# Four small normalisations of a recurrent convolution kernel, on GpSimd instead of VectorE

## The edit

The four VectorE instructions leave the blocks. GpSimd issues the same operation on the same slices after its power, each behind a signal that the high part of an h was written: of direction 0 step 0, direction 1 step 0, direction 0 step 1 and direction 1 step 1. ScalarE's high parts of x from the second frame and the core wait for these four as well.

```diff
-SECOND_ON_DVE = {(1, 1): (0,), (1, 2): (1,), (2, 0): (2,), (2, 1): (3,)}
+SECOND_ON_POOL = (0, 1, 2, 3)
...
-NORMED_ON_DVE = ((0, 1, 2, 3, 4), (0, 1, 2, 3, 4, 5), images_of(SECOND_ON_DVE), images_of(CORE_ON_DVE))
+NORMED_ON_DVE = ((0, 1, 2, 3, 4), (0, 1, 2, 3, 4, 5), (), images_of(CORE_ON_DVE))
...
             nc.gpsimd.tensor_tensor(out=x_scale[:], in0=gvar[:], in1=minus_half[:], op=ALU.pow) \
                 .then_inc(pow_done, 1)
+            pool.wait_ge(x_factor, 1)
+            for n, b in enumerate(SECOND_ON_POOL):
+                pool.wait_ge(h_hi_done[n % 2], 1 + n // 2)
+                nc.gpsimd.tensor_scalar(second(x_norm[:, b // 2, :, :, b % 2]), second(x32[:, b, :, :]),
+                                        gmean[:, b:b + 1], x_scale[:, b:b + 1],
+                                        ALU.subtract, ALU.mult).then_inc(x_normed_pool, 1)
...
                 act.wait_ge(x_normed_act, normed_until(part_of(cells), NORMED_ON_ACT))
+                if part_of(cells) >= SECOND:
+                    act.wait_ge(x_normed_pool, len(SECOND_ON_POOL))
...
                     for cells in SPLIT_IN_BLOCK.get((t, j), ()):
                         x_lo(cells)
-                    for b in SECOND_ON_DVE.get((t, j), ()):
-                        normalise(b, second)
```

More of the change, by code:

```diff
@@ L232, in build @@
         x_normed_act = sem("x_normed_act")
+        x_normed_pool = sem("x_normed_pool")
         x_hi_done = sem("x_hi_done")
```

## The computation

```python
def _gru_step(x, h, wih, whh):
    gi = x @ wih.T
    gh = h @ whh.T
    ...
    r = jax.nn.sigmoid(ir + hr)
    z = jax.nn.sigmoid(iz + hz)
    n = jnp.tanh(i_n + r * h_n)
    return (1.0 - z) * n + z * h
...
def step(h, xr):
    xi = xr.transpose(0, 2, 1).reshape(b * L, c)
    out = _gru_step(xi, h, wih, whh)
    ctx = out.reshape(b, L, c).transpose(0, 2, 1)
    h_new = jnp.tanh(_conv1d(ctx, cw, cb)).transpose(0, 2, 1).reshape(b * L, c)
    return (h_new, ctx)
...
x = x + conv_1x1(ctx_above, ctx_below, ctx_left) + b_comb   # of the group-normalised x
```

## Baseline

| what | value |
|---|---|
| device time, median of 3 | 341.11 us (340.92 to 341.3) |
| profiled execution: time, span | 341.09 us, 339.3 us |
| TensorE matmul busy | 321.5 us, 95% |
| VectorE busy | 291.5 us, 86% |
| ScalarE busy | 253.9 us, 75% |
| GpSimd busy | 11.0 us, 3%, 24 instructions |
| granted TensorE clock | 1.0 in all stretches |
| low part of a weight unit on VectorE (L670) | 0.60 us at 20.89 us, 0.61 us at 31.39 us |

### Profiler output for the unedited kernel

How to read it: one execution, slowest core, us unless ns; L and a number is a source line. 1 busy time by engine, 2 the same in 40 slices (tenths; PEclk the granted TensorE clock), 3 DMA queues, 4 the chain that set the end, 5 groups by cost and what they waited for, 6 DMA issues and landing times.

```text
span 339.3 us, 7733 instructions
## 1 busy us (share of the span) xinstructions
PE 321.5 (95%) x2723; PEld 261.0 (77%) x2723; DVE 291.5 (86%) x781; ACT 253.9 (75%) x593; POOL 11.0 (3%) x24
## 2 busy tenths in 40 slices
PE   0589999999999999999999999999999999999995
PEld 0237678888888888888888888888888888874443
DVE  1889999999999999999988888889898888894542
ACT  5979899999888887887777777777777777767600
POOL 2540000000000000000000000000000000000000
PEclk9999999999999999999999999999999999999999
DMA  7900000000000000000000000000000000000655
GB/s 297 411 19 4 0 2 0 2 3 1 2 2 0 3 2 1 2 0 3 0 0 0 0 0 0 0 0 0 0 0 0 0 0 0 0 2 0 198 149 149
DMA packets 11252, 10.61 MB, mean 31 GB/s; under 512 B 2529, under 2 KB 9825, under 8 KB 11233
## 3 DMA queue, kind: packets, MB, share of 16 engines
q1 hardware_dynamic: 11232, 10.36, 9.1%
HBM read 6.16 MB, written 4.19 MB: 31 GB/s over the span
## 4 chain that ended last, share of the span: by engine, by line
PE 87%; ACT 4%; DVE 3%; DMA 2%; issue 1%; POOL 1%; POOLq 0%; SPq 0%; ACTq 0%; DVEq 0%
PE rz_bank L909 23%; PE conv_bank L909 18%; PE rz_bank L912 11%; PE n_bank L909 11%; PE conv_bank L912 9%; PE n_bank L912 6%; DMA x<-x_dram 2%; PE rz_bank L1017 1%; PE rz_bank L1021 1%; PE rz_bank L1019 1%; PE n_bank L1017 1%; PE n_bank L1021 1%; PE n_bank L1019 1%; ACT w_parts L470 1%; PE conv_bank L1021 1%
## 5 line engine op out<-in xcount | busy, mean ns | idle before, releaser
L909 PE MATMUL conv_bank<-ctx_store,w_parts 128*128 (+1 forms) x558 | 106.7, 273 | 0.4
L909 PE MATMUL rz_bank<-x_rows,w_parts 128*128 (+1 forms) x378 | 77.7, 273 | 1.0 <-DVE x_rows L662 0.5
L909 PE MATMUL rz_bank<-h_parts,w_parts 128*128 128x256 f16 x372 | 76.2, 273 | 0.3 <-DVE h_parts L771 0.3
L524 ACT ACTIVATE nval<-npre 128x256 f32<-128x256 f32 x93 | 38.6, 415 | 48.0 <-DVE npre L766 48.0
L512 ACT ACTIVATE rz<-rz_bank,descale 128x512 f32<-128x512 f32 x93 | 63.9, 687 | 8.4 <-PE rz_bank L909 1.6
L912 PE MATMUL conv_bank<-ctx_store,w_parts 128*128 (+1 forms) x279 | 66.0, 273 | 0.0
L909 PEld LDWEIGHTS conv_bank<-ctx_store,w_parts 128*128 128x128 f16 x558 | 53.8, 97 | 14.6 <-DVE ctx_store L759 1.9
L748 DVE SCALAR_TENSOR_TENSOR npre<-n_bank,descale,rz 128x256 f32<-128x256 f32 x93 | 44.9, 483 | 15.5 <-ACT rz L512 14.2
L529 ACT ACTIVATE hval<-conv_bank,biases,descale 128x256 f32<-128x256 f32 x93 | 51.4, 553 | 0.3
L912 PE MATMUL rz_bank<-x_rows,w_parts 128*128 (+1 forms) x189 | 51.5, 273 | 0.0
L909 PE MATMUL n_bank<-x_rows,w_parts 128*128 128x256 f16 (+1 forms) x192 | 47.1, 273 | 0.0
(11 more groups left out here) (99 smaller groups left out, 417.3 us busy)
## 6 DMA issues: line engine op xcount, KB each, us to landing
x<-x_dram SPq DMA_DIRECT2D x8, 512.0 KB, 8.3
out_dram<-x_rows SPq DMA_DIRECT2D x7, 512.0 KB, 3.3
ctx_store<-weights_dram SPq DMA_DIRECT2D x3, 576.0 KB, 5.1
out_dram<-x_rows SPq DMA_DIRECT2D x2, 256.0 KB, 2.6
ctx_store<-weights_dram SPq DMA_DIRECT2D x1, 192.0 KB, 12.0
biases<-biases_dram SPq DMA_DIRECT2D x1, 2.0 KB, 11.7
```

Of the source, the lines that this page charges most:

```text
L524: nc.scalar.activation(nval[k][:], npre[k][:], ACT.Tanh).then_inc(n_done[k], 1)
L909: last = nc.tensor.matmul(out, w_block(HI, k, n), parts(hi_or_lo), start=start, stop=stop and hi_or_lo == LO, skip_group_check=True)
```

## Timing with the edit

Change in run time: -0.28%.

| | before | after |
|---|---|---|
| device time, median of 14 runs | 341.01 us | 340.10 us |
| ratio of the times, 95% interval | | 0.9972 (0.9965 to 0.998) |
| span of the profiled execution | 339.3 us | 338.3 us |
| VectorE busy, instructions | 291.5 us, 781 | 290.9 us, 777 |
| GpSimd busy, instructions | 11.0 us, 24 | 16.4 us, 28 |

The account below looks back on a forecast made before the run. VectorE was taken to bound the four changed blocks and TensorE nearly everything behind them. Four blocks at 0.25 us make 1.0 us, so 341.11 - 1.0 = 340.1 us, with a range of 339.6 to 340.7 us.

Parts of the forecast that it names:

- What the four instructions were worth: In the four changed blocks, 0.29 us off VectorE's 3.19 us; at most 0.26 us gained a block, 0.25 taken, 1.0 us altogether.
- That the limit passes to TensorE: In the four changed blocks, VectorE would need 2.90 us, just under TensorE's 2.93 us, so TensorE would set the pace.
- That the gain is cut at the next limit: In the four changed blocks, VectorE's 0.29 us would gain only 3.19 - 2.93 = 0.26 us a block at most.
- That it stays won: Behind the four blocks TensorE bounds nearly everything, so the 1.0 us won would last until the end.
- GpSimd's durations: On GpSimd, idle from about 22 us on, each moved normalisation would take 0.4 to 0.9 us.
- Little contention: VectorE beside GpSimd would hardly slow: its weight instruction took 0.60 us beside a busy GpSimd, 0.61 us beside an idle one.
- the rival by which contention eats the gain: Tight blocks and opening: GpSimd's strided accesses slow VectorE's instructions over 0.3 us each, giving 341.9 us; chance of slower 0.04.

## Review

### Why the prediction was right

The cause of the gain is that VectorE, and not TensorE, set the pace of four blocks, and the change took it below TensorE's pace there. Before, these blocks took 3.19, 3.19, 3.19 and 3.16 us from one convolution to the next, while the blocks right behind them took 2.95 us; after, all four take 2.95 us. That adds up to 0.93 us, and the medians differ by 0.91 us (341.01 and 340.10 us). With the same four operations put back on VectorE at their old places, while GpSimd went on doing them as well, the kernel took 341.12 us, 0.9998 of the kernel before, and the blocks took 3.19 us again.

- **What the four instructions were worth.** The prediction took the distance of starts, 0.29 us, and not the 0.37 us of duration, and cut it at TensorE's limit: 3.19 - 2.93 = 0.26 us a block, rounded to 0.25, so 1.0 us and 340.1 us. Measured: 0.24, 0.24, 0.24 and 0.21 us. VectorE's need came out as forecast: in the changed kernel its contexts follow at 2.91, 2.90 and 2.92 us in the first three blocks, where 2.90 us was said. TensorE's pace was 2.95 us rather than the 2.93 us worked out from the 368 matmuls of a 40 us window; at 2.95 us a block they would be 366, and the window counts two more that only reach over its edge (its two halves count 185 each, 370 together).
- **That the limit passes to TensorE.** It did: 94 matmuls ran between 40 and 50 us, where 86 had run. The waits of TensorE's weight loads for the low part of the context (0.32, 0.32, 0.32 and 0.29 us), which VectorE writes two places behind the removed instruction, are gone, and they were most of the gain: 0.21 of 0.24 us in the first block. The prediction had not named this wait.
- **That the gain is cut at the next limit.** The same four operations, added to VectorE in the changed kernel, cost 0.95 us in the old blocks, where VectorE then needed 3.16 to 3.19 us a block, about 0.45 us in four later blocks where it needed 3.09 us, and nothing that the trace shows where it needed 3.03 us at most, since a lag of 0.1 us is made up in the next block. With only two of the four instructions moved, the kernel took 0.9982 of the time before, and the two blocks left lost 0.14 and 0.21 us.
- **That it stays won.** Nothing behind the four blocks gave it back. From the first context in them to the last context of the kernel it is 269.99 us before and 269.06 us after, the same 0.93 us; between 80 and 120 us TensorE is busy for 40.00 of 40 us in both.
- **GpSimd's durations.** This term was mis-sized. The estimate was 0.4 to 0.9 us for one operation, scaled from operations of twice the size at 0.83 and 0.92 us. Two took 1.08 us in the blocks, and two took 1.55 and 1.63 us in the opening, the stretch ahead of the four blocks in which the last weights are still being made. It did not matter: the last one ended at 43.81 us, and the first piece of x cut from their data was read at 52.01 us.
- **Contention.** "Little contention" was right for the time and argued from poor evidence, a weight instruction beside GpSimd's power of eight elements. VectorE's starts in the first of these blocks have the same distances, to within 0.01 us, as in a kernel in which nothing normalises the four frames: the removed 0.29 us is all that is missing (3.19 to 2.91 us). In the opening one cut of x took 0.57 us instead of 0.47 us beside GpSimd, and a wait behind it became shorter by about as much (0.33 instead of 0.45 us). With the normalisation of the four frames left out altogether the kernel took 339.99 us, 0.9973 of the time before, to the changed kernel's 0.9972, and the stretch from the first of these contexts to the last took 269.06 us in both. So the rival by which contention eats the gain had no share that can be measured. The 341.9 us that the prediction gave for it was not worked out from rows, and only two of GpSimd's four operations ran in the tight blocks.

### What to carry to other kernels

Price an instruction that moves off an engine by the distance of starts it holds, and cut this at how far its engine exceeds the next limit in that very block: here 0.29 us were worth 0.24 us in tight blocks and nothing in roomy ones. Look for such blocks by comparing the distance between recurring instructions along the timeline (3.19 against 2.95 us), since the busy share of VectorE was 9.90 of 10 us with and without the bottleneck. Where a gain is smaller than the scatter of the times, as the last 0.1 to 0.3 us here, compare a long stretch between two recurring instructions in the traces: it was 269.06 us in four kernels. An idle engine that is several times slower, as GpSimd with 1.1 to 1.6 us against VectorE's 0.37 us, is good enough where the data is needed 8 us later.

### What the runs showed of the hardware that was not expected

GpSimd's operation was stretched by VectorE, not the other way round. In the kernel in which VectorE does the four operations as well, GpSimd's two in the blocks took 1.37 us instead of 1.08 us:

```profile
40.04 1.37 POOL L439 TENSOR_SCALAR ctx_store<-x,gmean,x_scale 128x192 f32<-128x192 f32 x1 [7.21 <-ACT h_parts L553]
43.23 1.37 POOL L439 TENSOR_SCALAR ctx_store<-x,gmean,x_scale 128x192 f32<-128x192 f32 x1 [1.82 <-ACT h_parts L553]
```

VectorE's extra instruction did not run beside them: its place ended at 39.68 us. It delays the VectorE instructions behind it by 0.29 us, while GpSimd starts as far behind the context as before (1.29 and 1.30 us), and GpSimd's end follows one of those VectorE instructions. This is the second half of the tanh's argument, which reads one input from PSUM and one from SBUF. In the changed kernel and in this one it stands here:

```profile
39.91 0.48 DVE L777 SCALAR_TENSOR_TENSOR npre<-n_bank,descale,npre 128x256 f32<-128x256 f32 x1
```

```profile
40.43 0.47 DVE L784 SCALAR_TENSOR_TENSOR npre<-n_bank,descale,npre 128x256 f32<-128x256 f32 x1
```

GpSimd's operation ended 0.99 us after the start of this instruction in the changed kernel (40.90 us) and 0.98 us after it here (41.41 us). Over all eight operations that ran in the blocks of these two kernels and of the one in which GpSimd works one round later, it was 0.98 to 1.03 us. Started 0.08 or 0.09 us ahead of it, the operation took 1.08 us; started 0.39 us ahead, 1.37 us; started together with it, 1.03 us. The VectorE instruction just ahead of it makes the low part of the context and reads both inputs from SBUF. That fits an operation that waits while VectorE reads both inputs from SBUF and gets going when VectorE reads one from PSUM; it was not tried by itself.

The Trainium skill, "SBUF — State Buffer", section "Who interferes with whom", says that a VectorE instruction with two SBUF inputs contends with a GpSimd instruction that reads SBUF, and that the order of issue decides which of the two blocks. The trace agrees in that GpSimd was held up, 1.37 us against 1.03 us. It does not show the reverse in the blocks: VectorE's instructions with two SBUF inputs kept their distances to within 0.01 us beside GpSimd's 1.08 us, and so did the low part of the context that started at 40.08 us, 0.04 us behind the start that the profile shows for GpSimd's operation of 1.37 us.

In the opening the same operation took 1.54 to 1.64 us. Its images are not the reason: started one round later, the same two took 1.03 and 1.08 us. Which of the instructions beside it stretch it in the opening is open.
